# An attention layer with its feed-forward part: fp32r scores in two row tiles, and both row maxima of a step ahead of its score tiles

## The chip, the cores and the metric

One Trainium2 chip, eight cores. Each core computes one sequence of the batch of eight by the same program, and no core talks to another. The metric is the device time of the slowest core in microseconds (us); the median of several runs is what counts.

## What is computed

Each core has x of 512 tokens by 256 features, 16 heads of 16 features:

```python
q, k, v = x @ Wq.T, x @ Wk.T, x @ Wv.T          # split into 16 heads of 16
s = einsum('htd,hsd->hts', q, k) / 4
e = exp(s - max(s, axis=-1))
out = (e @ v) / (sum(e) + 1e-8)
x = layernorm(x + out @ Wo.T + bo)
gate, up = x @ (wg/127).T, x @ (wu/127).T       # 768 hidden
x = layernorm(x + (silu(gate) * up) @ (wd/127).T)
```

## The kernel before

**Scores.** q and k are wanted to nearly fp32. Both are projected with fp32r matmuls (high and low parts of x and of the weights, three products of two feature halves each: six matmuls of 512 columns per 128 output rows, L621), then cut into three bf16 parts (L422, L490 to L499). One head's rows are laid below each other, six blocks of 16 (Q_TERMS, K_TERMS), so that one bf16 matmul over 96 rows gives the whole product. The blocks get there by DMA: function `stack` (L305) issues one transfer per block and operand, 13 on SP's queue and 4 on POOL's, and the first row maximum waits for 11 of them (L640 to L643).

**Row maxima.** For each head and 128 queries a matmul gives 128x512 scores into one of three banks (rm_ps, L646) and DVE reduces them to the negative maximum (L515). A unit is four heads by one half (256) of the queries: eight such tiles. After each unit POOL cuts the maxima into three bf16 parts (L377 to L382), TensorE turns them (L662), DVE copies them (L522), and one DMA on SP's queue writes them as three more rows under q, beside rows of ones under k (L331).

**Scores again, turned.** A second matmul (L682, 99 rows: 96 and the three of the maxima) gives keys by queries with the maximum already taken off, two heads of 256 queries per bank, two banks in turn; ACT takes the exponential (L437). The product with v (and with ones, for the denominator) runs in fp32, four heads side by side in column tiles of 32 (L697), into pv_ps.

**Order.** `build_order` writes one list of events, and each engine executes its own events of it in order. A step s holds two row-maximum tiles of step s, two score tiles of step a = s - LAG (LAG is 8), and every second step the sixteen product matmuls of two earlier steps. Before, a step is score, row maximum, score, row maximum, and then products. Steps 0 to 7 have row maxima only, with a matmul on zeros after each (keep_warm), steps 8 to 31 both, steps 32 to 39 scores and products only. BETWEEN puts the turning, division and output projection of the finished parts between steps; TAIL holds what is behind the last step, mostly the feed-forward part. Before the loop, WARM matmuls on zeros run while the inputs are loaded (L602).

## Time and profile before

| | |
|---|---|
| median of 3 runs | 123.78 us (123.42 to 123.89) |
| profiled execution | 123.51 us |
| its span, slowest core | 121.7 us (cores from 119.7) |
| TensorE busy | 97.2 us, 80% |
| DVE, ACT, POOL busy | 76.1, 55.4, 34.3 us |
| granted clock of TensorE, mean | 0.92 |

The span is the time from the first to the last instruction of that core; 1.8 us of the profiled execution lie outside it. Matmuls are pipelined, so a row's duration of one matmul is longer than the distance to the next.

### The profile page before, as it was taken

How to read it: one execution, taken by the hardware profiler on the slowest of the kernel's cores; microseconds unless marked ns; L12 is line 12 of the kernel's file. 1: busy time of each engine (PE TensorE's matmuls, PEld its weight loads, DVE VectorE, ACT ScalarE, POOL GpSimd, SP SyncE). 2: the span in 40 equal slices, each digit the busy share in tenths (PEclk: the TensorE clock that was granted, in tenths of full speed). 3: DMA queues.
4: the chain of work that ended last, by engine and by line, in shares of the span. 5: the costliest groups of instructions: out<-in, count | busy, mean ns of one | idle time of the engine just before them, and what ended most of it. 6: DMA issues, size and time to landing. Idle time of an engine off the chain costs nothing.

```text
span 121.7 us, 1995 instructions; the slowest of 8 cores (119.7 to 121.7 us)
## 1 busy us (share of the span) xinstructions
PE 97.2 (80%) x737; PEld 58.6 (48%) x737; DVE 76.1 (63%) x151; ACT 55.4 (46%) x105; POOL 34.3 (28%) x75
## 2 busy tenths in 40 slices
PE   6599960009982699999999999999888999899910
PEld 2276840003220343454445444557454799799900
DVE  5555910007996274788877779793631498876672
ACT  4245350000000363767878676685898353355200
POOL 5002599000043300514222130502300006265840
PEclk9999998555999657999999999999999999999995
DMA  2886999999996310050505033060000000000004
GB/s 89 251 152 259 145 120 130 123 109 121 111 111 65 84 51 2 0 130 4 125 12 130 6 71 66 3 128 0 7 0 0 0 5 0 0 0 5 0 2 170
DMA packets 7412, 8.48 MB, mean 70 GB/s; under 512 B 603, under 2 KB 6251, under 8 KB 7403
## 3 DMA queue, kind: packets, MB, share of 16 engines
q1 hardware_dynamic: 4555, 5.47, 28.0%
q0 software_dynamic: 2848, 2.88, 12.5%
q8 instruction: 6, 0.10, 0.4%
q14 instruction: 3, 0.02, 0.1%
HBM read 4.59 MB, written 0.52 MB: 42 GB/s over the span
## 4 chain that ended last, share of the span: by engine, by line
PE 55%; DMA 20%; DVE 10%; ACT 5%; SPq 3%; issue 2%; POOL 1%; POOLq 1%; DVEq 0%; ACTq 0%
PE pv_ps L697 14%; PE sc_ps L682 13%; DMA qk<-parts 10%; PE rm_ps L646 10%; DMA wqk_in<-wqk 5%; DMA qk<-mrows 4%; DVE negmax L515 4%; ACT e L437 3%; PE fi_ps L767 3%; PE rm_ps L784 2%; PE rm_ps L767 2%; PE sc_ps L767 2%; SPq L305 1%; PE sc_ps L735 1%; PE fi_ps L735 1%
## 5 line engine op out<-in xcount | busy, mean ns | idle before, releaser
L515 DVE TENSOR_REDUCE negmax<-rm_ps 128x1 f32<-128x512 f32 x64 | 40.9, 684 | 23.8 <-PE rm_ps L646 23.8
L437 ACT ACTIVATE e<-sc_ps 128x512 f32<-128x512 f32 x60 | 33.6, 598 | 35.2 <-PE sc_ps L682 33.5
L646 PE MATMUL rm_ps<-qk 96*128 96x512 bf16 x64 | 26.9, 420 | 10.1 <-DMA qk<-parts 10.1
L682 PE MATMUL sc_ps<-qk 99*128 99x256 bf16 x120 | 23.9, 288 | 4.8 <-DMA qk<-mrows 3.3
L682 PEld LDWEIGHTS sc_ps<-qk 99*128 99x128 bf16 x120 | 9.2, 100 | 18.2 <-ACT e L437 8.2
L697 PE MATMUL pv_ps<-e,v 128*32 128x256 f32 x256 | 17.9, 396 | 0.0
L377 POOL TENSOR_TENSOR mparts<-negmax,zeros 128x8 bf16<-128x8 f32 x8 | 1.5, 193 | 48.6 <-DVE negmax L515 48.6
L646 PEld LDWEIGHTS rm_ps<-qk 96*128 96x128 bf16 x64 | 6.7, 105 | 15.6 <-issue 11.7
L697 PEld LDWEIGHTS pv_ps<-e,v 128*32 128x32 f32 x256 | 6.8, 112 | 8.2 <-issue 5.0
L402 POOL TENSOR_TENSOR hl<-hf,hh 128x512 fp32r<-128x512 f32 x6 | 7.8, 1294 | 4.7 <-ACT hh L409 4.6
L654 PE MATMUL fi_ps<-zeros 128*128 128x512 bf16 x18 | 7.6, 430 | 0.0
L396 POOL TENSOR_TENSOR veps<-mv,eps_ln 128x2 f32<-128x2 f32 x4 | 0.9, 216 | 18.1 <-DVE mv L585 18.0
L305 POOL DMA_DIRECT2D qk<-parts x4 | 2.3, 580 | 9.8 <-ACT parts L409 8.5
L409 ACT ACTIVATE hh<-hf 128x512 fp32r<-128x512 f32 x6 | 3.8, 630 | 2.7 <-DVE hf L562 2.7
L409 ACT ACTIVATE oT<-pv_ps 128x256 f32<-128x256 f32 x8 | 3.1, 383 | 3.6 <-PE pv_ps L697 3.5
L602 PE MATMUL rm_ps<-zeros 128*128 128x512 bf16 x7 | 3.2, 630 | 1.2 <-DVE zeros L468 1.2
L409 ACT ACTIVATE wqkh<-wqk_in 128x256 fp32r<-128x256 f32 (+1 forms) x3 | 1.4, 483 | 4.9 <-DMA wqk_in<-wqk 4.9
L621 PE MATMUL fi_ps<-xh,wqkh 128*128 128x512 f32 x4 | 2.5, 633 | 1.3 <-ACT wqkh L409 1.3
L522 DVE COPY mrows<-rm_ps 16x256 bf16<-16x256 bf16 x8 | 2.2, 270 | 2.1 <-PE rm_ps L662 2.1
L593 DVE TENSOR_SCALAR x<-res,mv,rstd 128x256 f32<-128x256 f32 x4 | 2.4, 645 | 1.6 <-POOL rstd L398 1.6
L482 DVE TENSOR_TENSOR wqkl<-wqk_in,wqkh 128x256 fp32r<-128x256 f32 (+1 forms) x3 | 1.5, 512 | 2.7 <-ACT wqkh L409 2.7
L581 DVE BATCH_NORM_STATS2 stats<-res 128x6 f32<-128x256 f32 x8 | 3.0, 410 | 0.0
(161 smaller groups left out, 168.9 us busy)
## 6 DMA issues: line engine op xcount, KB each, us to landing
qk<-parts SPq DMA_DIRECT2D x7, 256.0 KB, 16.2
qk<-parts SPq DMA_DIRECT2D x6, 128.0 KB, 8.2
wgT<-wg POOLq DMA_DIRECT2D x2, 384.0 KB, 4.1
wuT<-wu POOLq DMA_DIRECT2D x2, 384.0 KB, 3.7
wdT<-wd POOLq DMA_DIRECT2D x2, 384.0 KB, 4.1
x_in<-xT SPq DMA_DIRECT2D x2, 256.0 KB, 3.4
wvo_in<-wvo SPq DMA_DIRECT2D x2, 256.0 KB, 5.7
xb<-x_tok SPq DMA_DIRECT2D x1, 512.0 KB, 7.7
```

The lines of the kernel that those rows point to most:

```text
L305: eng.dma_start(qk[DH * row:DH * (row + 1), HM * m:HM * (m + 1), operands, :], parts[:, m, at[0]:at[-1] + 1:max(at[-1] - at[0], 1), :]).th ...
L402: nc.gpsimd.tensor_tensor(h_tiles(hl, half, k), ffn_slot(hf, half, k), h_tiles(hh, half, k).bitcast(F32), ALU.subtract).then_inc(hl_done, 1)
L409: return nc.scalar.activation(dst, src, ACT.Copy)
L437: nc.scalar.activation(flat(e[:, a % RING, 2 * b:2 * b + 2, :]), score_bank(2 * a + b)[0], ACT.Exp, scale=DH ** -0.5).then_inc(exp_done, 1)
L515: nc.vector.tensor_reduce(negmax[:, u % 2, i // 4, i % 4:i % 4 + 1], rm_ps[:, n % RM_BANKS, :], AX.X, ALU.max, negate=True).then_inc(rm_fr ...
L581: last = nc.vector.bn_stats(stats[:, n, t, :], res[:, half, t, :])
L602: mm(rm_ps[:, 0, :], zeros[:, 0:P], zeros[:, :], start=True, stop=True)
L646: mm(rm_ps[:, n % RM_BANKS, :], qs[0:KQ, h, t * P:(t + 1) * P], ks[0:KQ, h, :], start=True, stop=True).then_inc(rm_full, 1)
L654: mm(fi_ps[:, 0, :], zeros[:, 0:P], zeros[:, :], start=True, stop=True)
L682: last = mm(bank[:, j * TH:(j + 1) * TH], ks[0:KM, h, kt * P:(kt + 1) * P], qs[0:KM, h, TH * half:TH * (half + 1)], start=True, stop=True)
L697: last = mm(pv_ps[VC * j:VC * (j + 1), 0:TH], v1[:, kt, 4 * quad + j, :], e[:, a % RING, j, :], start=(kt == 0), stop=(kt == TT - 1), tile ...
L767: last = mm(ffn_banks(half, k)[which][:, i * TH:(i + 1) * TH], (wgT, wuT)[which][:, c, g * P:(g + 1) * P], part[:, half, c, :], start=(q = ...
```

## The change

The scores' operands become fp32r: one high and one low part each, three blocks of 16 rows (low and high, high and high) instead of six bf16 blocks. 48 rows fit in half of the array's rows, so half of the heads lie at partition 0 and half at partition 64 (`rows_of`), and a step's two row-maximum tiles belong to different halves, as do its two score tiles. The rows of the first four heads (slots 0 and 1) come straight out of the projection: the weights are copied four times side by side (own_h, own_l), and DVE makes the low block by subtracting the copied high part. The second four heads' rows are picked by matmuls with 0/1 matrices (`select`). Only the third and fourth four heads are stacked by DMA: 16 issues on SP and 8 on POOL, 64 KB each. The projections of these parts and of v move into the row-maximum steps (AFTER, BETWEEN 8 to 10), keep_warm goes, WARM doubles. The order of units changes (UNIT_ORDER: both halves of the first heads first). A step is now two row maxima, then two score tiles, with a third score bank. The three rows of the maxima go by two DMAs per unit, and ACT copies them. Loads are reordered; x's first half goes on ACT's queue and two feed-forward loads are issued early by POOL. Division is done per four heads, and part of the second half's output projection moves from TAIL into steps 35 to 38.

```diff
+GROUPS = 2
...
+ROWS = 64
+KQ = 3 * DH
+KM = KQ + 3
...
-SP_STACKS = (((0, Q_ONLY), (1, Q_ONLY), (3, Q_ONLY), (4, BOTH), (3, K_ONLY), (1, K_ONLY), (0, K_ONLY)),
-             ((2, BOTH), (3, BOTH), (4, BOTH), (1, BOTH), (5, BOTH), (0, BOTH)))
-POOL_STACKS = ((2, Q_ONLY), (5, Q_ONLY), (2, K_ONLY), (5, K_ONLY))
...
+HIGH_STACKS = [(block, which, group) for block, which in ((0, 0), (1, 0), (1, 1), (2, 1)) for group in range(GROUPS)]
+LOW_STACKS = [(block, which, group) for block, which in ((Q_LOW, 0), (K_LOW, 1)) for group in range(GROUPS)]
+UNIT_ORDER = ((0, 0), (1, 0), (0, 1), (0, 2), (0, 3), (1, 1), (1, 2), (1, 3))
+FFN_LOADS, EARLY_LOADS = 6, 2
...
-WARM = 7
+WARM = 14
...
+AFTER = {
+    1: [("low", 1), ("project", 2, 0)],
+    3: [("project", 2, 1)],
+    5: [("select", 0), ("select", 1)],
+    7: [("low", 2), ("select", 2)],
+    9: [("project", 3, 0)],
+    11: [("select", 3)],
+    13: [("project", 3, 1)],
+    15: [("low", 3), ("values", 0)],
+}
...
 BETWEEN = {
+    8: [("values", 1)],
+    9: [("values", 2)],
+    10: [("values", 3)],
+    17: [("output_weights",)],
     13: [("turn_o", 0, 0)],
-    17: [("turn_o", 0, 1)],
-    21: [("turn_o", 0, 2)],
-    25: [("turn_o", 0, 3), ("divide", 0, 0, 4)],
-    28: [("turn_att", 0, 0), ("turn_att", 0, 1)],
-    29: [("split_att", 0, 0), ("split_att", 0, 1)],
-    31: [("out_proj", 0, 0), ("out_proj", 0, 1)],
-    36: [("stats", 0), ("apply", 0), ("turn_x1", 0), ("split_x1", 0), ("turn_o", 1, 0)],
-    39: [("turn_o", 1, 1), ("turn_o", 1, 2)],
+    14: [("divide", 0, 0)],
+    17: [("turn_o", 1, 0)],
+    18: [("divide", 1, 0)],
+    21: [("turn_o", 0, 1)],
+    22: [("divide", 0, 1)],
+    25: [("turn_o", 0, 2)],
+    26: [("divide", 0, 2)],
+    24: [("output_weights",)],
+    29: [("turn_o", 0, 3), ("divide", 0, 3)],
+    31: [("turn_att", 0, 0), ("turn_att", 0, 1)],
+    32: [("split_att", 0, 1)],
+    33: [("out_proj", 0, 0), ("out_proj", 0, 1), ("turn_o", 1, 1)],
+    34: [("divide", 1, 1)],
+    35: [("stats", 0), ("apply", 0), ("turn_att", 1, 0)],
+    36: [("split_att", 1, 0), ("turn_x1", 0), ("split_x1", 0)],
+    37: [("out_proj", 1, 0), ("turn_o", 1, 2)],
+    38: [("divide", 1, 2)],
 }
...
-    ("divide", 1, 0, 3), ("gate", 0, 0), ("turn_o", 1, 3), ("divide", 1, 3, 4), ("turn_att", 1, 0), ("up", 0, 0),
-    ("split_att", 1, 0), ("tanh", 0, 0), ("turn_att", 1, 1), ("pg", 0, 0), ("out_proj", 1, 0), ("split_att", 1, 1),
+    ("gate", 0, 0), ("turn_o", 1, 3), ("divide", 1, 3), ("up", 0, 0), ("turn_att", 1, 1),
+    ("tanh", 0, 0), ("pg", 0, 0), ("split_att", 1, 1),
...
-        if s == 0:
-            order.append(("keep_warm", 2))
         for b in range(2):
-            if 0 <= a < RM_STEPS:
-                order.append(("score", a, b))
...
                 order.append(("rowmax", n))
-                if a < 0:
-                    order.append(("keep_warm", 1))
+                order += AFTER.get(n, [])
                 if n % TILES_U == TILES_U - 1:
                     order.append(("split_max", n // TILES_U))
...
+                    if n // TILES_U == 7:
+                        order.append(("output_weights_low",))
+                    if n // TILES_U >= UNITS - TT:
+                        order.append(("add_bias", n // TILES_U - (UNITS - TT)))
...
                 if n >= TILES_U and n % TILES_U == 2:
                     order.append(("turn_max", n // TILES_U - 1))
+        if 0 <= a < RM_STEPS:
+            order += [("score", a, 0), ("score", a, 1)]
         if 0 <= a - PVLAG < RM_STEPS and (a - PVLAG) % 2:
             order += [("product", a - PVLAG - 1), ("product", a - PVLAG)]
...
-            return u // QUADS, u % QUADS
+            return UNIT_ORDER[u]
...
-            return u, 4 * quad + i % 4, HT * half + i // 4, i
...
+            return k // 2, 1 - k % 2, (sc_ps, fi_ps)[k // 2][:, k % 2, :]
...
+            third = fi_ps[:, 1, :] if n < RING_DONE else rm_ps[:, 2, :]
+            return (sc_ps[:, 0, :], sc_ps[:, 1, :], third)[n % 3]
...
-            at = [3 * which + (Q_TERMS, K_TERMS)[which][row] for which in chosen]
-            eng.dma_start(qk[DH * row:DH * (row + 1), HM * m:HM * (m + 1), operands, :],
-                          parts[:, m, at[0]:at[-1] + 1:max(at[-1] - at[0], 1), :]).then_inc(done, 16)
+        def stack(eng, done, n, block, which, group):
+            low = block == (Q_LOW, K_LOW)[which]
+            eng.wait_ge(pl_done if low else ph_done, n)
+            first = ROWS * which + 2 * DH * group
+            eng.dma_start(qk[ROWS * group + DH * block:ROWS * group + DH * (block + 1), 2 * n:2 * n + 2, which, :].bitcast(F32),
...
-            for k in range(2):
-                sp.dma_start(x_in[:, k, :], xT[:, k, :]).then_inc(x_landed[k], 16)
-                m, operands = W_CUTS[k]
-                sp.dma_start(wqk_in[:, m, operands], wqk[:, m, operands]).then_inc(wqk_landed[k], 16)
+            sp.dma_start(wqk_in[:, 0], wqk[:, 0]).then_inc(wqk_landed[0], 16)
+            sp.dma_start(x_in[:, 1, :], xT[:, 1, :]).then_inc(x_landed[1], 16)
+            sp.dma_start(wqk_in[:, 1], wqk[:, 1]).then_inc(wqk_landed[1], 16)
+            sp.dma_start(wqk_in[:, 2:4], wqk[:, 2:4]).then_inc(wqk_landed[2], 16)
             sp.dma_start(wvo_in[:, 0], wvo[:, 0]).then_inc(wv_landed, 16)
-            m, operands = W_CUTS[2]
-            sp.dma_start(wqk_in[:, m, operands], wqk[:, m, operands]).then_inc(wqk_landed[2], 16)
             sp.dma_start(wvo_in[:, 1], wvo[:, 1]).then_inc(wo_landed, 16)
+            sp.dma_start(bo_rows[:, :], bo.broadcast_to([P, D])).then_inc(bo_landed, 16)
             sp.dma_start(xb[:, :, :], x_tok).then_inc(tok_landed, 16)
...
-            sp.dma_start(bo_rows[:, :], bo.broadcast_to([P, D])).then_inc(bo_landed, 16)
-            sp.wait_ge(ones_done, 1)
-            sp.dma_start(ks[KQ:KM, :, :], ones[:, :].unsqueeze(1).broadcast_to([3, H, T])).then_inc(ones_in, 16)
-            for m in range(MT):
-                for move in SP_STACKS[m]:
-                    stack(sp, m, *move, stacked[m])
+            for move in HIGH_STACKS[:5]:
+                stack(sp, stacked[0], 2, *move)
             for u in range(UNITS):
                 half, quad = unit(u)
...
+                sp.wait_ge(mrow_done, u + 1)
+                if u == 0:
...
+                for group in range(GROUPS):
+                    first = ROWS * group + KQ
+                    sp.dma_start(qs[first:first + 3, 2 * quad:2 * quad + 2, TH * half:TH * (half + 1)].bitcast(F32),
+                                 mrows[6 * group:6 * group + 6, u % 2, :].bitcast(F32)).then_inc(mrow_in[u], 16)
+                if u == 0:
+                    for move in HIGH_STACKS[5:] + LOW_STACKS:
+                        stack(sp, stacked[0], 2, *move)
+                elif u == 1:
+                    for move in LOW_STACKS:
+                        stack(sp, stacked[1], 3, *move)
...
-            for move in POOL_STACKS:
-                stack(pool, 0, *move, pool_stacked)
...
-                    nc.gpsimd.tensor_tensor(mrest[:, k], m, part[0], ALU.subtract).then_inc(m_step, 1)
+                    nc.gpsimd.tensor_tensor(rest, m, part[0], ALU.subtract).then_inc(m_step, 1)
                     pool.wait_ge(m_step, 2 * u + 2)
-                    nc.gpsimd.tensor_tensor(part[2], mrest[:, k], part[1], ALU.subtract).then_inc(m_split, 1)
-                    if u < TT:
...
+                    if u == 0:
+                        pool.wait_ge(chosen_done, 4)
+                        write_ones(pool, slice(2, SLOTS), ones_in[1])
+                    elif u == 1:
+                        for move in HIGH_STACKS:
+                            stack(pool, pool_stacked, 3, *move)
+                elif event[0] == "output_weights_low":
...
+            act.dma_start(x_in[:, 0, :], xT[:, 0, :]).then_inc(x_landed[0], 16)
+            act.wait_ge(wqk_landed[0], 16)
+            for c in range(CT):
+                copy(by_head(own_h, c),
+                     four_times(wqk_in[:, 0], c)).then_inc(own_h_done, 1)
+            act.wait_ge(x_landed[1], 16)
+            copy(xh[:, 1, :], x_in[:, 1, :]).then_inc(xh_done[1], 1)
+            act.wait_ge(wqk_landed[1], 16)
+            copy(wqkh[:, 1], wqk_in[:, 1]).then_inc(wqkh_done, 1)
+            for k in range(4):
+                act.wait_ge(rows_full, k + 1)
+                copy(high[:, k, :], own_rows(k)[2]).then_inc(high_done, 1)
+                if k == 1:
+                    act.wait_ge(wqk_landed[2], 16)
+                    copy(wqkh[:, 2:4], wqk_in[:, 2:4]).then_inc(wqkh_done, 1)
+            act.wait_ge(part_full, 1)
+            copy(parts[:, 0, 0, :], part_bank(1)).then_inc(ph_done, 1)
+            act.wait_ge(wv_landed, 16)
+            copy(wvoh[:, 0], wvo_in[:, 0]).then_inc(wvoh_done, 1)
...
                     half, quad = unit(u)
                     act.wait_ge(pv_done, STEPS_U * (u + 1))
...
+                    nc.scalar.activation(oT[:, half, quad, :], pv_ps[:, 0:TH], ACT.Identity, bias=eps_rows[:, 1:2]).then_inc(ot_done, 1)
+                elif event[0] == "turn_max":
...
+            terms = [(own_h, xh), (own_h, xl), (own_l, xh)]
+            for c in range(CT):
+                for k in range(4):
+                    slot, which, bank = own_rows(k)
...
-            warmed = False
+                            pe.wait_ge(own_h_done if w is own_h else own_l_done, c + 1)
+                        last = mm(bank, own_columns(w, c, slot, which), x[:, c, :], start=(c == 0 and n == 0),
+                                  stop=(c == CT - 1 and n == len(terms) - 1))
+                    if c == CT - 1:
+                        last.then_inc(rows_full, 1)
...
+                for i, (w, x) in enumerate(terms):
+                    if w is wqkh:
+                        pe.wait_ge(wqkh_done, min(n, 2))
+                    else:
...
+                if event[0] == "project":
+                    n, c = event[1:]
+                    if c == 0:
+                        pe.wait_ge(rows_done, n - 1)
+                    project(n, c)
+                elif event[0] == "low":
+                    n = event[1]
+                    if n == 1:
+                        pe.wait_ge(minus_done, 1)
+                    pe.wait_ge(ph_done, n)
+                    mm(part_bank(n), minus_ident[:, :], parts[:, n - 1, 0, :], start=False, stop=True,
+                       skip_group_check=True).then_inc(low_full, 1)
...
+                    slot, which, bank = chosen_rows(k)
+                    if k == 0:
...
+                elif event[0] == "values":
...
+                        pe.wait_ge(chosen_done, 4)
+                    last = split_product(v_bank(t // 2)[:, (t % 2) * D:(t % 2 + 1) * D],
+                                         [lambda c, x=x, t=t: x[:, c, t * P:(t + 1) * P] for x in (xh, xl)],
...
+                    if event[1] == 2:
+                        pe.wait_ge(rows_done, 4)
                     if n >= RM_BANKS:
...
                     if kt == 0 and b == 0:
-                        pe.wait_ge(mrow_in[u], 16)
...
+                        pe.wait_ge(mrow_in[u], 16 * GROUPS)
+                    n = 2 * a + b
+                    bank = score_bank(n)
...
+                        pe.wait_ge(exp_done, n - 2)
+                    if RING_DONE <= n < RING_DONE + 3 and n % 3 == 2:
...
+                        slot = 2 * quad + j
+                        last = mm(bank[:, j * TH:(j + 1) * TH], ks[rows_of(b, KM), slot, kt * P:(kt + 1) * P],
+                                  qs[rows_of(b, KM), slot, TH * half:TH * (half + 1)], start=True, stop=True)
```

## Rows read from the trace of the kernel before

**Rows 1.** The page: the span, and the granted clock of TensorE by slices, in tenths.

```profile
span 121.7 us, 1995 instructions; the slowest of 8 cores (119.7 to 121.7 us)
...
PEclk9999998555999657999999999999999999999995
```

**Rows 2.** The chain that ended last: start us, us, what.

```profile
14.67 12.36 DMA qk<-parts
...
27.16 0.59 PE rm_ps L646
...
30.34 4.88 DVE negmax L515 x8
...
35.44 5.03 DMA qk<-mrows
...
40.59 0.59 PE sc_ps L682 x2
...
56.59 1.00 PE pv_ps L697 x16
...
63.18 1.00 PE pv_ps L697 x16
...
95.45 1.11 PE fi_ps L767 x8
...
115.77 0.76 DVE res L574 x2
```

**Rows 3.** The timeline from 0 to 15 us: start us, us, engine, line, operation.

```profile
1.20 3.17 PE L602 MATMUL rm_ps<-zeros 128*128 128x512 bf16 x7 [1.20 <-DVE zeros L468]
...
3.48 0.43 DVE L473 CAST xh<-x_in 128x512 fp32r<-128x512 f32 x1 [0.87 <-DMA x_in<-xT]
...
5.09 0.42 ACT L409 ACTIVATE wqkh<-wqk_in 128x256 fp32r<-128x256 f32 x1 [3.07 <-DMA wqk_in<-wqk]
...
8.77 0.63 PE L621 MATMUL fi_ps<-xl,wqkh 128*128 128x512 f32 x1
...
9.20 0.63 PE L621 MATMUL fi_ps<-xh,wqkl 128*128 128x512 f32 x1
...
12.30 0.39 PE L621 MATMUL sc_ps<-xl,wqkh 128*128 128x512 f32 x1
...
12.53 0.39 PE L621 MATMUL sc_ps<-xh,wqkl 128*128 128x512 f32 x1
```

**Rows 4.** Groups by line and form: busy us, mean ns, idle before, releaser.

```profile
L515 DVE TENSOR_REDUCE negmax<-rm_ps 128x1 f32<-128x512 f32 x64 | 40.9, 684 | 23.8 <-PE rm_ps L646 23.8
L437 ACT ACTIVATE e<-sc_ps 128x512 f32<-128x512 f32 x60 | 33.6, 598 | 35.2 <-PE sc_ps L682 33.5
...
L490 DVE TENSOR_TENSOR rest<-sc_ps,parts 128x512 f32<-128x512 f32 x2 | 1.3, 682 | 0.0
```

**Rows 5.** The timeline from 56.5 to 63.3 us, one turn of the loop.

```profile
59.07 0.70 SPq L331 DMA_DIRECT2D qk<-mrows  x1
...
59.60 0.38 PE L646 MATMUL rm_ps<-qk 96*128 96x512 bf16 x1
...
59.91 1.07 PE L697 MATMUL pv_ps<-e,v 128*32 128x256 f32 x16
...
60.91 0.39 PE L682 MATMUL sc_ps<-qk 99*128 99x256 bf16 x2
...
61.14 0.38 PE L646 MATMUL rm_ps<-qk 96*128 96x512 bf16 x1
...
61.40 2.30 ACT L437 ACTIVATE e<-sc_ps 128x512 f32<-128x512 f32 x4 [0.90 <-PE sc_ps L682]
...
62.11 0.13 PEld L682 LDWEIGHTS sc_ps<-qk 99*128 99x128 bf16 x2 [0.54 <-DMA qk<-mrows]
```

**Rows 6.** Busy us by stage, loop and after it: PE, PEld, DVE, ACT, POOL, clock, DMA.

```profile
50.00:63.18 13.18, 12.82 (x124) 6.18 (x128) 10.45 (x19) 9.62 (x20) 4.23 (x13) 1.00 0.27 62
...
83.60:94.20 10.60, 9.67 (x113) 5.29 (x111) 3.34 (x11) 9.18 (x20) 1.32 (x5) 1.00 0.01 2
```

481 lines of the change are left out of this document (275 added, 206 removed).

## Prediction

> **What bounds the kernel now.** I read the clock and span first, then the chain of waits, then the timeline of the head and of one turn of the loop, and last the groups for the price of one instruction. The span is 121.7 us and TensorE's granted clock is full but for two stretches, near 25 to 33 us and near 40 to 47 us [rows 1]; both follow a time in which TensorE had nothing to do.
>
> The chain divides the span into five stretches [rows 2]. Up to 27.16 us the first row maximum waits, 12.36 us of that for the stacking transfers alone. From 27.16 to 40.59 only row maxima run: DVE takes eight of them in 4.88 us, a pace of 0.61 (one lasts 0.684 from start to end [rows 4]), and at the end the first score tile waits 5.03 us for the maxima's own transfer. From 40.59 to 83.6 both tiles run. There products begin at 56.59 and again, four steps later, at 63.18: 6.59 us per four steps, TensorE busy 12.82 of 13.18 us [rows 6]. From 83.6 to 95.45 only scores and products remain, and ACT is busy 9.18 of 10.60 us there [rows 6]. From 95.45 feed-forward matmuls follow each other to the residual at 115.77 and the end.
>
> One turn of the loop [rows 5]: sixteen products take 1.00 us (59.91 to 60.91). Two score matmuls take 0.23 (60.91 to 61.14), and ACT starts their exponential 0.49 us after they began. Four exponentials last 2.30, 0.575 each. ACT had been idle for 0.90 before. So the loop is TensorE's, with a pause of ACT behind each group of products.
>
> **The head.** Removed: the wait for eleven stacks. In its place stand 24 own-row matmuls and six of the first projection, all of 512 columns. Such a matmul follows the one before after 0.43 us at 1.2 GHz and after 0.23 at 2.4 (8.77 to 9.20, 12.30 to 12.53) [rows 3]. Operands: x's first half was in use at 3.48 and the first weights, second in SP's queue, at 5.09 [rows 3]; first in their queue I take them at 4.0, between the two. ACT then makes two copies of 512 columns (0.60 each, as its exponential of that size [rows 4]) and DVE four subtractions (0.68 [rows 4]), ready to 5.8 for the first feature half and 7.2 for the second. The fourteen warming matmuls start at 1.20 and take 0.43 each while the clock is low, as seven took 3.17 [rows 3]; cold throughout they end at 7.2. In the trace the projections, behind a pause, still run at the low level at 9.20 and at the high one at 12.30. Now the warming runs into them without a pause; I take it that the clock is full at 5.4 (an estimate, between the two ends below), so the last four warming matmuls run at 0.23: end 6.4. Then 24 x 0.23 = 5.5 gives 11.9, six more give 13.3, and the first row maximum starts at 13.2 instead of 27.16: minus 14.0. If the clock stays low up to there it is 7.2 + 30 x 0.43 = 20.1, the bound on one side; on the other, operands and clock as early as seen give 12.2.
>
> **Row-maximum steps.** DVE first turns four own rows (0.68 each, the last two behind ACT's copies), so its first reduction is at about 14.0. Sixteen reductions are 9.8 us. TensorE has 16 row maxima and, moved in, twelve projection matmuls, three low, eight select and six of v: 1.8 + 23 x 0.23 + 6 x 0.12 = 7.8 us if the two halves of the array overlap, 9.6 if not. It is in order, and each low or select waits for an ACT copy of 0.60, so I add 1.5 for gaps: 25.3 for DVE. The first score tile needs the first unit's maxima: reduced at 18.8, cut by POOL 19.7, turned behind the eleventh row maximum at 20.0, copied by ACT 20.7, then two issues on SP. One issue begun at 59.07 had released TensorE at 62.11, 3.04 later [rows 5]; a second issue adds 0.70: 24.5. SP's queue holds five stacks ahead of it, issued by 20. ACT, with eleven copies, is not late. So scores start at 24.9, 11.7 after the first row maximum against 13.4: minus 1.7. What is next late is the third group's stacks: seven issues of about 0.6 behind the maxima's on SP, to 26.5, landed about 29, wanted at step 12, about 30. The second unit's maxima go behind them, landed about 30 too. POOL's queue issues eight stacks before the third unit's cut, wanted only at 31. These three are covered by about a microsecond, and cost what they are later than that, once.
>
> **The loop.** A score or row-maximum matmul of fp32r costs 0.23 per 512 columns as bf16 does [rows 3, 5]. What is gained is overlap. The nearest rows are the products: sixteen of 256 columns in 1.00 us, 0.0625 each, where one bf16 score matmul of 256 columns takes 0.115 [rows 5]: column tiles do overlap. No row has row tiles. Bounds: a pair of row maxima costs 0.23 (full overlap) or 0.46 (none). I take 0.23. A step then has 0.58 of scores and maxima (the second and third score matmul overlap too) and 0.50 of products, 1.08 against 1.38.
>
> That is not the price of the step, because ACT and TensorE wait for each other. Follow one group of products from its start: 1.00 products; 0.23 the row-maximum pair, which now stands between products and scores; 0.49 until ACT starts; two exponentials 1.15; 0.07 until the next products, which need the second: 2.94 per two steps. The third bank allows score tiles ahead, but the order puts the next pair behind the products. Twice that, 0.25 for the turning of the maxima, which lies in the same gap, and 0.10 because their second transfer comes 4.7 us after turning where 4.5 are given: 6.2 per four steps. The 0.38 copies of the attention rows lie in ACT's gap. DVE needs eight reductions of 0.61 and 0.5 of division, 5.4: it is not the bound. 24 steps at 6.2 per four are 37.2; the first two have no products (minus 0.3), and three v projections of 0.7 add 0.7 beyond cover: 37.6 against 43.0, minus 5.4. Half of what TensorE saves is lost to the position of the pair.
>
> A rule speaks against the row tiles. First the row: between the last row maximum (59.60, whose columns take 0.22) and the products (59.91) lie 0.09 us, and behind the products the scores follow at once [rows 5], so changing from full array to column tiles and back costs 0.09 at most here. The Trainium skill, TensorEngine Tiling (Array Packing), Key Properties, says that changing the tiling mode, other than changing the tile, drains TensorE. By the row nothing is added to the sum; by the rule two changes more for each turning.
>
> **Steps 32 to 40.** Output projection of the first half (twelve matmuls, 1.4 us) moves in here from step 31, with half of the second's (0.7) and 0.4 of turning; a cycle without pair was 1.00 + 0.49 + 1.15 = 2.6 of which TensorE needs 1.9, so 0.7 is hidden each time. I take plus 1.5: 13.3 against 11.85. Bounds plus 0 (all hidden) and plus 2.5 (none).
>
> **Tail.** Six matmuls of output projection and one turning leave it, 0.9 us of a TensorE that is busy nearly throughout; I take minus 0.7, bounds 0 and minus 1.0.
>
> **Sum.** 121.7 - 14.0 - 1.7 - 5.4 + 1.5 - 0.7 = 101.4 us of span. With 1.8 outside it the profiled time is 103.2. The profiled execution was 0.27 below the median, so the median is 103.4, 16% below 123.78.
>
> **Rivals.** *A, the row tiles do not overlap.* The cycle is 3.17, four steps 6.7, the loop 40.6 (+3.0), the row-maximum steps +1.0, the steps behind +0.5: 107.9. For it: no row shows row tiles. Against: column tiles overlap.
> *B, ACT and TensorE do not wait in turn* (the third bank carries ACT over), DVE's 5.4 per four steps rule, loop 32.8: 98.6. For: DVE's and ACT's own work both fit in 5.4. Against: 0.90 us of ACT's idleness in today's turn.
> *C, the maxima's second transfer is late.* One microsecond more per unit, of which 0.2 is slack, over six units: 108.2. For: 5.03 us when it shared the queues with stacks. Against: 3.04 in the quiet loop.
> *D, mode drains.* Four changes more per four steps, each between 0.09 (above) and 0.16 (a matmul pair's 0.38 less its 0.22) [rows 5], over six units 2.2 to 3.8: 106.4. This is the rule above, in this kernel's own durations; against it speaks the missing gap behind the products.
> *E, the clock falls in the loop and the kernel is slower.* TensorE would be busy about 1.18 us of each 1.55, 76%, against 97% now. At 1.2 GHz from step 8 on, products take 2.00, pair 0.43, score to ACT 0.6: 4.25 per cycle, 9.0 per four steps, loop 54.4 (+16.8), steps behind +7: 127.2. It decides once the clock costs over 20.4 us. For: it was half twice in this profile [rows 1]. Against: both times behind idle TensorE, and it stayed full at 9.67 busy of 10.60 [rows 6].
>
> **Chances.** Forecast 0.47 (own range 101 to 105.5), A 0.13, B 0.17, C 0.13, D 0.07, E 0.03. The predicted time is the forecast's. Range 98.5 to 109: it takes in A to D; beyond it are E, a cold head (up to +7) and two rivals at once, together under 0.2. Half a percent, 0.6 us, is about what a measurement can tell from no change; only E is on the other side. Faster 0.96, same 0.01, slower 0.03.
>
> **What would show it.** First row maximum near 13.2 and first exponential near 25.3. Pairs of row maxima starting within 0.05 us of each other (A: 0.23 apart). Products every 2.9 to 3.2 us, ACT idle about 0.6 behind them (B: none). No wait of scores on the maxima's rows beyond 0.3 (C). Granted clock 1.00 from 10 us on (E). The prediction is wrong if a stack or a copy is later in the row-maximum steps than counted: there a dozen in-order waits meet, each hidden by less than a microsecond.

## The result, and the profile after

The changed kernel took 119.84 us (median of four executions, 119.70 to 127.00) against 123.75 for the kernel before on the same chip: ratio 0.969, interval 0.964 to 0.973. The forecast was 103.4, its range 98.5 to 109. The sign was right, the size was not: 3% were gained where 16% were expected. Medians here and below are over all executions; ratios use only those in which no half of the chip's cores ran over 1% longer than the other at a lower clock and whose time is within 1.5% of the kernel's fastest, which is why a ratio can lie below the quotient of two medians.

First the span and mean granted clock of the cores in the profiled execution (127.0 us):

```profile
core 0: 117.3 us, clock 0.823
core 1: 117.4 us, clock 0.824
core 2: 115.8 us, clock 0.940
core 3: 108.5 us, clock 0.987
core 4: 125.2 us, clock 0.834
core 5: 109.6 us, clock 0.987
core 6: 116.6 us, clock 0.828
core 7: 117.2 us, clock 0.827
```

Three kinds of core run one program here. Before, all eight lay between 119.7 and 121.7 us. Cores 3 and 5 had the full clock: 108.5 and 109.6. Cores 0, 1, 6 and 7 stood at 0.82, near 117. Core 4 has the mean of 0.83 too, in another way, and core 2 the same for a shorter time. Their granted clock (last but two of the columns, behind the busy time of PE, PEld, DVE, ACT and POOL), first core 1:

```profile
8.00:10.00 2.00, 2.00 (x11) 1.63 (x10) 0.00 (x0) 0.00 (x0) 2.00 (x6) 1.00 1.02 306
10.00:12.00 2.00, 2.00 (x10) 1.67 (x9) 1.12 (x2) 1.76 (x4) 0.31 (x1) 0.90 0.57 126
12.00:14.00 2.00, 2.00 (x10) 1.37 (x8) 1.69 (x3) 1.03 (x3) 1.28 (x1) 0.81 1.09 295
14.00:50.00 36.00, 35.22 (x228) 20.75 (x228) 25.72 (x43) 21.82 (x41) 12.05 (x31) 0.81 0.31 73
```

Then core 4:

```profile
34.00:36.00 2.00, 0.58 (x6) 0.54 (x6) 0.53 (x2) 0.53 (x2) 1.27 (x5) 0.95 0.46 111
36.00:74.00 38.00, 38.00 (x224) 19.83 (x226) 20.35 (x36) 19.66 (x39) 6.08 (x18) 0.50 0.20 44
```

Core 1 falls to 0.81 while TensorE is busy without a gap, in the matmuls that make the rows of the first heads (own_h, own_l; own-row matmuls below), and keeps that to the end. Core 0 beside it falls within the same microsecond, cores 6 and 7 together at 14; the granted clock of 0.81 occurs nowhere in the trace of before. Core 4 falls to half clock, the lower of the two levels, behind a wait for stacks, and stays there for 38 us, TensorE busy in all of them:

```profile
35.42 0.50 PE L827 MATMUL rm_ps<-qk 48*128 48x512 f32 x2 [2.01 <-DMA qk<-parts]
```

In each of the four executions two pairs of neighbours (0 and 1, 2 and 3, 4 and 5, 6 and 7) stood at 0.82 to 0.83, up to 118.1 us of span. The metric is the slowest core, so in three of the four it reads these cores: 118.0 and the 1.8 outside the span give 119.8. In the profiled one it reads core 4.

Core 3 is the one to hold against the forecast. Its head, timeline (beside [rows 3]):

```profile
1.20 5.87 PE L732 MATMUL rm_ps<-zeros 128*128 128x512 bf16 x14 [1.20 <-DVE zeros L608]
...
5.45 0.43 DVE L623 CAST xh<-x_in 128x512 fp32r<-128x512 f32 x1 [2.63 <-DMA x_in<-xT]
...
6.52 1.39 DVE L628 TENSOR_TENSOR own_l<-wqk_in,own_h 128x512 fp32r<-128x512 f32 x2
6.71 0.58 PE L750 MATMUL sc_ps<-xh,own_h 128*128 128x512 f32 x1
7.13 0.40 PE L750 MATMUL sc_ps<-xl,own_h 128*128 128x512 f32 x1
7.40 0.47 PE L750 MATMUL sc_ps<-xh,own_l 128*128 128x512 f32 x1
7.71 0.40 PE L750 MATMUL sc_ps<-xh,own_h 128*128 128x512 f32 x1
...
13.94 0.50 PE L827 MATMUL rm_ps<-qk 48*128 48x512 f32 x2
...
26.67 0.41 PE L867 MATMUL sc_ps<-qk 51*128 51x256 f32 x4
```

And its chain from there (beside [rows 2]):

```profile
15.95 0.43 PE rm_ps L827 x2
16.38 0.89 PE sc_ps L763 x3
...
30.02 4.25 DMA qk<-parts
...
38.61 1.00 PE pv_ps L884 x16
39.61 0.47 PE rm_ps L827 x2
40.08 0.69 DVE negmax L650
40.82 0.50 PE rm_ps L827
41.55 1.00 PE pv_ps L884 x16
...
48.05 1.00 PE pv_ps L884 x16
...
67.53 1.04 PE pv_ps L884 x16
69.97 1.82 PE fi_ps L921 x12
72.45 1.00 PE pv_ps L884 x16
```

By stages, us, core 3 in both kernels:

| stage | before | forecast | after |
|---|---|---|---|
| to the first row maximum | 27.16 | 13.2 | 13.94 |
| from there to the first score | 13.43 | 11.7 | 12.73 |
| loop (24 steps) | 43.0 | 37.6 | 40.2 |
| steps 32 to 40 | 11.85 | 13.3 | 15.55 |
| tail | 26.25 | 25.55 | 26.05 |

The head's gain is there: the 12.36 us of stacking transfers in front of the first row maximum are gone, and scores begin 13.9 us earlier. That is more than the whole gain of this core, 13.2 us. The loop turns in 6.50 us (41.55 to 48.05) instead of 6.59, where 6.2 were forecast. Its stage is 2.8 shorter, but 1.4 of that is the first half's output projection, which moved into steps 32 to 40; the two stages together are 0.9 longer than before (part of the second half's projection came into them from the tail as well). Each stage is longer than forecast; together they make 7.1 us. The turn of the loop, timeline (beside [rows 5]):

```profile
52.54 0.50 PE L827 MATMUL rm_ps<-qk 48*128 48x512 f32 x2
52.87 0.41 PE L867 MATMUL sc_ps<-qk 51*128 51x256 f32 x4
53.07 2.48 DVE L650 TENSOR_REDUCE negmax<-rm_ps 128x1 f32<-128x512 f32 x4
53.12 0.39 PE L827 MATMUL rm_ps<-qk 48*128 48x512 f32 x1
53.38 1.09 ACT L566 ACTIVATE e<-sc_ps 128x512 f32<-128x512 f32 x2 [0.80 <-PE sc_ps L867]
53.82 0.50 PE L827 MATMUL rm_ps<-qk 48*128 48x512 f32 x1 [0.31 <-DVE negmax L650]
```

### The profile page after: what moved, and what is told of

It is laid out like the page before. It is cut to its first block, busy times and chain, and to the rows that moved or that the text cites. A ratio compares the mean times of both kernels' runs of the same rounds, so it can differ in the third digit from the quotient of the medians.

```text
span 125.2 us, 2092 instructions; the slowest of 8 cores (108.5 to 125.2 us)
## 1 busy us (share of the span) xinstructions
PE 112.5 (90%) x755; PEld 71.3 (57%) x755; DVE 73.6 (59%) x151; ACT 64.3 (51%) x123; POOL 42.1 (34%) x95
## 3 DMA queue, kind: packets, MB, share of 16 engines
q0 software_dynamic: 3104, 2.98, 10.8%
## 4 chain that ended last, share of the span: by engine, by line
PE 73%; DMA 8%; DVE 6%; SPq 4%; ACT 3%; issue 2%; POOL 1%; POOLq 1%; DVEq 0%
PE pv_ps L884 17%; PE rm_ps L827 16%; PE sc_ps L867 7%; DMA qk<-parts 4%; SPq L373 4%; DMA x_in<-xT 4%; PE fi_ps L955 3%; PE sc_ps L763 3%; PE fi_ps L867 3%; PE fi_ps L895 2%; PE rm_ps L972 2%; PE fi_ps L750 2%; PE sc_ps L750 2%; PE fi_ps L794 2%; PE rm_ps L955 2%
## 5 line engine op out<-in xcount | busy, mean ns | idle before, releaser
L566 ACT ACTIVATE e<-sc_ps 128x512 f32<-128x512 f32 x43 | 24.5, 596 | 14.4 <-PE sc_ps L867 10.3
L827 PE MATMUL rm_ps<-qk 48*128 48x512 f32 x64 | 27.3, 629 | 2.0 <-DMA qk<-parts 2.0
L884 PE MATMUL pv_ps<-e,v 128*32 128x256 f32 x256 | 24.2, 510 | 0.7 <-ACT e L566 0.7
L827 PEld LDWEIGHTS rm_ps<-qk 48*128 48x128 f32 x64 | 10.4, 235 | 17.4 <-issue 8.6
L867 PE MATMUL sc_ps<-qk 51*128 51x256 f32 x86 | 19.0, 368 | 0.0
L867 PEld LDWEIGHTS sc_ps<-qk 51*128 51x128 f32 x86 | 15.8, 250 | 2.2 <-ACT e L566 0.6
L566 ACT ACTIVATE e<-fi_ps 128x512 f32<-128x512 f32 x16 | 9.5, 595 | 8.1 <-PE sc_ps L867 4.5
L867 PE MATMUL fi_ps<-qk 51*128 51x256 f32 x32 | 9.4, 388 | 0.0
L507 POOL TENSOR_TENSOR hl<-wvo_in,hh 128x512 fp32r<-128x512 f32 x6 | 7.8, 1293 | 4.7 <-ACT hh L514 4.6
L867 PEld LDWEIGHTS fi_ps<-qk 51*128 51x128 f32 x32 | 8.3, 274 | 0.6
```

What stands on the lines that cost most here:

```text
L507: nc.gpsimd.tensor_tensor(h_tiles(hl, half, k), ffn_slot(hf, half, k), h_tiles(hh, half, k).bitcast(F32), ALU.subtract).then_inc(hl_done, 1)
L566: nc.scalar.activation(flat(e[:, a % RING, 2 * b:2 * b + 2, :]), score_bank(2 * a + b), ACT.Exp, scale=DH ** -0.5).then_inc(exp_done, 1)
L827: mm(rm_ps[:, n % RM_BANKS, :], qs[rows_of(group, KQ), slot, t * P:(t + 1) * P], ks[rows_of(group, KQ), slot, :], start=True, stop=True).t ...
L867: last = mm(bank[:, j * TH:(j + 1) * TH], ks[rows_of(b, KM), slot, kt * P:(kt + 1) * P], qs[rows_of(b, KM), slot, TH * half:TH * (half + 1 ...
L884: last = mm(pv_ps[VC * j:VC * (j + 1), 0:TH], v1[:, kt, 4 * quad + j, :], e[:, a % RING, j, :], start=(kt == 0), stop=(kt == TT - 1), tile ...
```

## The experiments

Each ran beside the kernel before on its own chip (medians there 123.48 to 123.94). Full-clock span means the median span of all cores of all executions whose mean granted clock was 0.98 or more; it takes most of the clock's accidents out. For the changed kernel it was 109.0 on the first chip (13 cores). A pair is counted where two neighbours both have a mean near 0.82 or below.

**One cost undone at a time.** The warming as before:

```diff
-WARM = 14
+WARM = 7
```

> The changed kernel with 7 instead of 14 warming matmuls. In the changed kernel four to six of the eight cores are granted 0.81 of the clock from about 11 us to the end (spans 117 to 118 us), the others 1.00 (108.5). Theory S (a step): TensorE goes from matmuls on zeros at the full clock straight to the projections, and that step brings the lower grant; with 7 it pauses and begins the projections at the half clock, as the kernel before did, so all cores stay at 1.00: the projections take about 2 us more, spans near 110.5, time near 112. Theory L (load held over the loop): the fall comes from what the cores do for tens of us, so it comes a little later or at the same place, and the time is 119 to 121.

Measured: 116.63 us (112.38 to 133.90, six executions), ratio 0.914 (0.903 to 0.925); full-clock span 109.7. One execution had a pair at 0.82, two had a single core below 0.80. The ratio rests on two of the six executions.

The pair of row maxima given up, new number format kept (score, row maximum, score, row maximum):

```diff
         for b in range(2):
+            if 0 <= a < RM_STEPS:
+                order.append(("score", a, b))
...
-        if 0 <= a < RM_STEPS:
-            order += [("score", a, 0), ("score", a, 1)]
```

> The changed kernel with the step's order as in the kernel before: score, row maximum, score, row maximum. If the position of the pair is what costs (forecast: the pair stands between products and scores, and ACT waits 0.8 us), four steps at the full clock fall from 6.50 towards 6.0 and the time by 2 to 4 us. If the pair and the four score matmuls only overlap when issued in this order (two halves side by side), four steps become longer, 6.6 to 7.0, and the time rises by 1 to 4 us. Both read on a core with clock 1.00.

Measured: 115.96 us (112.02 to 117.72, four executions); full-clock span 107.35, 1.65 us shorter; the loop takes 6.30 per four steps. Two of the four executions had a pair. Not all of the order's worth is gained: at three new units scores on core 3 now wait 0.69, 0.71 and 0.45 us for the maxima's rows.

Overlap taken away from the pair: both row maxima of a step in the same half of the array's rows.

```diff
-            group, g, t = 1 - i % 2, i // 2 % 2, i // 4
+            group, g, t = 1 - i // 2 % 2, i % 2, i // 4
```

> The changed kernel with a step's two row maxima in the same half of the array's rows (heads of one group one after the other), so that they cannot overlap; all else the same. If the halves overlap as the forecast took it, the pair costs 0.23 us more in the loop and four steps at the full clock rise from 6.50 to about 6.9, the span by 2 to 3 us. If they did not overlap, nothing changes (within 0.3 us).

Measured: 126.16 us (113.46 to 149.89, six executions, three with pairs, one with a core at 0.65); full-clock span 111.6 (35 cores), 2.6 us longer; loop 6.72. Core 3, timeline, start in the first column: the two row maxima of a step now start 0.33 apart, and what overlaps is a row maximum and a score, or a step's second row maximum and the next step's first (the third line):

```profile
46.66 0.49 PE L827 MATMUL rm_ps<-qk 48*128 48x512 f32 x1
46.67 0.50 PE L867 MATMUL fi_ps<-qk 51*128 51x256 f32 x2
46.99 0.41 PE L827 MATMUL rm_ps<-qk 48*128 48x512 f32 x2
47.23 0.40 PE L867 MATMUL sc_ps<-qk 51*128 51x256 f32 x2
```

So the row tiles do overlap, and rival A is out. The 2.6 us are what the overlap within a step's pair is worth; the overlap that is left was not taken away, so this run doesn't test the 4.5 that A's price gave all of it.

**The kernel before with the longer warming.**

```diff
-WARM = 7
+WARM = 14
```

> The kernel before with 14 warming matmuls, so its projections begin at the full clock with no pause, but its wait for the stacks stays. Theory S (a step from zeros at full clock to projections): some cores are granted 0.81 from about 11 us on, perhaps lifted again by the wait for the stacks. Theory L (load held over tens of us): granted clock as before, and the time within 1.5 us of 123.8, a little less because the projections are ahead.

Measured: 124.27 us, ratio 1.002 (0.998 to 1.006). In three of ten executions a pair of neighbours had a mean clock of 0.78 to 0.79 and the time was 131.5 us or more; with the warming of seven there was none in 13 beside it, nor in any of its 61 executions on all chips. The pairs do not need fp32r operands or row tiles.

**The clock, on another chip.** The changed kernel unaltered:

> The changed kernel unaltered, on the chip of the next three. Theory S (continuous TensorE work from matmuls on zeros into the projections at the full clock makes pairs of neighbouring cores fall to 0.81): most executions have one or more pairs at 0.81 to 0.83 and the time is 117 to 120. Rival H (it was the chip of the first measurement): few pairs fall here, and the time is near 111 to 113.

Measured: 123.78 us (111.91 to 129.73, six executions); no pair with a mean of 0.82 in any; full-clock span 108.8. But four executions had a single core with a mean of 0.80 to 0.875. The profiled one, core 1, its scores and then its windows:

```profile
54.65 0.38 PE L867 MATMUL fi_ps<-qk 51*128 51x256 f32 x1 [0.62 <-DMA qk<-mrows]
```

```profile
53.00:56.00 3.00, 2.07 (x19) 1.07 (x21) 2.28 (x4) 1.84 (x4) 1.67 (x6) 0.89 0.08 17
56.00:59.00 3.00, 3.00 (x17) 1.26 (x9) 1.05 (x2) 1.70 (x4) 0.57 (x1) 0.50 0.57 104
59.00:80.00 21.00, 20.25 (x123) 11.11 (x123) 9.66 (x18) 11.07 (x22) 4.12 (x11) 0.50 0.03 6
```

Behind two waits, 0.31 and 0.62 us, TensorE drops to half clock and is there for the whole of 56 to 80 us. Cores 6 and 7 of the same execution stood at 0.81 together from about 14 to 17 us, TensorE busy 2.67 and 3.00 of the 3.00, and had the full clock again from 17.5 to 50; both spans are 108.6. Three kernels more on that chip. WARM 7, the interleaved order, and the last three high stacks of the third group on POOL's queue:

```diff
+            for move in HIGH_STACKS[5:]:
+                stack(pool, early_stacked, 2, *move)
...
-                    for move in HIGH_STACKS[5:] + LOW_STACKS:
+                    for move in LOW_STACKS:
```

> Three edits together: 7 warming matmuls; score, row maximum, score, row maximum as the order of a step; and three of the third group's stacks issued by POOL behind its v weights instead of by SP behind the maxima's rows. Theory: the order gives 1.2 us over the loop (6.30 against 6.50 per four steps), the stacks 1 to 1.5, the warming keeps the clock: cores at the full clock near 106 us, time 108 to 111, below every other kernel here. Rival: the stacks only move the wait (maxima's rows of the second unit), then 110 to 113.

Measured: 111.94 us (110.88 to 115.73, six executions), ratio 0.900 (0.894 to 0.906), one core in 48 below 0.93.

The low parts of x, and those of the weights of the first four heads' q and k, set to zero, so that their products are left out of the result:

```diff
-            nc.vector.tensor_tensor(xl[:, 0, :], x_in[:, 0, :], xh[:, 0, :].bitcast(F32), ALU.subtract).then_inc(xl_done, 1)
+            nc.vector.tensor_tensor(xl[:, 0, :], x_in[:, 0, :], x_in[:, 0, :], ALU.subtract).then_inc(xl_done, 1)
...
-                                        by_head(own_h, c).bitcast(F32),
+                                        four_times(wqk_in[:, 0], c),
```

> The changed kernel with 14 warming matmuls and every instruction kept, but the low parts of x and of the first heads' weights are zero (x minus x instead of x minus its high part), so two of three projection matmuls have a zero operand. It leaves out the low-order correction. Theory P (pairs fall because of what the array draws, not of how busy its instructions keep it): pairs at 0.81 become rare, time 110 to 113. Rival (busy time alone counts): as the unaltered kernel, 117 to 120.

Measured: 112.87 us (110.52 to 129.61, six executions), ratio 0.898, one execution with two slow cores (0.797 and 0.858). No core of its profiled execution stands at 0.81, where two cores of the unaltered kernel's did for 3 us. That is one execution against one, and neither kernel had a pair by its mean on this chip, so it does not settle what makes the pairs.

The three stacks alone on POOL, WARM 14 and the order as changed:

> The changed kernel with three of the third group's stacking transfers issued by POOL, which is idle there, before the maxima's rows, instead of by SP behind them. On a core at the full clock TensorE waits 0.9 us for stacks at step 12 in the changed kernel and DVE 1.3 for TensorE. If SP's queue is the cause, the wait at step 12 ends and the span at full clock falls from 108.5 by 0.8 to 1.7 us; if something else is late next (the second unit's maxima), by under 0.4.

Measured: 111.57 and 111.67 us (two executions); full-clock span 108.9. In the unaltered kernel's profiled execution on this chip the stacks had cost at most 0.29 us on a core, so little was to be gained. Here too two neighbours, cores 4 and 5, were at 0.81 from about 14.3 to 17.2 us, TensorE busy in all of it, and back at full clock behind it.

**The gaps of the loop and of the drain.** Output projection of the first half split over steps 33 and 35:

```diff
-    33: [("out_proj", 0, 0), ("out_proj", 0, 1), ("turn_o", 1, 1)],
+    33: [("out_proj", 0, 0), ("turn_o", 1, 1)],
...
-    35: [("stats", 0), ("apply", 0), ("turn_att", 1, 0)],
+    35: [("out_proj", 0, 1), ("stats", 0), ("apply", 0), ("turn_att", 1, 0)],
...
+    38: [("divide", 1, 2), ("turn_x1", 0), ("split_x1", 0)],
```

> The changed kernel with the first half's output projection split: six of its twelve matmuls stay in step 33, six go to step 35 with the statistics behind them, and the turning and splitting of the first normalised half go from step 36 to 38. In the changed kernel the products of steps 32 and 34 are 4.92 us apart at the full clock, where the kernel before had 2.56. If the twelve matmuls in one gap are the cause, that distance falls to about 4.2, the next one rises by at most 0.3, and the span falls by 0.4 to 0.8 us. If the wait for the last maxima's rows and the changes between full array and row tiles are, it stays above 4.7.

Measured: 115.00 and 122.10 us (two executions, two pairs in the second). On core 0 the distance of the products fell as expected, 4.92 to 4.22 us (66.47 to 70.69), and was lost again two groups of products on:

```profile
77.17 0.36 PE L921 MATMUL rm_ps<-wvoh,atth 128*128 128x256 f32 x1 [1.97 <-DVE attl L670]
```

The second half's projection now waits for its operand's low part on DVE; full-clock span 110.5 (seven cores), no gain. Then `turn_o` directly behind `turn_max`, to save mode changes (changes between row tiles, column tiles and the full array):

```diff
+TURNED = {13: [("turn_o", 0, 0)], 17: [("turn_o", 1, 0)], 21: [("turn_o", 0, 1)], 25: [("turn_o", 0, 2)], 29: [("turn_o", 0, 3)]}
...
                     order.append(("turn_max", n // TILES_U - 1))
+                    order += TURNED.get(s, [])
```

> The changed kernel with the turning of the attention rows put directly behind the turning of the maxima (steps 13 to 29), so that TensorE changes between row tiles and the full array twice less in four steps. Rival D of the prediction (each change costs): four steps at the full clock fall from 6.50 us to 6.2 to 6.35, the span by 0.7 to 1.5 us. If changes cost nothing, the turning only moves ahead of the score tiles and waits for ACT's copy: 6.5 to 6.7.

Measured: 113.67 and 126.43 us (two executions, a pair in the second); the loop got slower, 6.90 per four steps, full-clock span 110.8. The scores behind the two turnings come later, ACT with them, and TensorE then waits 0.27 for ACT. What two changes less would be worth by themselves doesn't show here. The second transfer of the maxima on POOL's queue:

```diff
-                for group in range(GROUPS):
+                for group in range(1):
...
+                    pool.wait_ge(mrow_done, u + 1)
+                    pool.dma_start(qs[ROWS + KQ:ROWS + KQ + 3, 2 * quad:2 * quad + 2, TH * half:TH * (half + 1)].bitcast(F32),
+                                   mrows[6:12, u % 2, :].bitcast(F32)).then_inc(mrow_in1[u], 16)
```

> The changed kernel with the second of the two transfers of the maxima's rows issued by POOL, beside the first on SP, not behind it. Rival C of the prediction (the second transfer is late): the score tiles no longer wait at the start of a unit and four steps fall from 6.50 to 6.3 us. If that transfer is hidden at this pace (theory: it is, since ACT is waited for first), four steps stay at 6.50 within 0.05, and POOL's own stacks delay the second unit's rows by up to 1 us.

Measured: 134.16 us (130.54 to 138.37, four executions). The loop kept its 6.50, so rival C is out there. What it broke is the first score, which waits on all eight cores, 2.67 to 3.35 us. POOL on core 5, timeline:

```profile
24.85 1.12 POOL L386 DMA_DIRECT2D qk<-ones  x2 [2.54 <-ACT qk L521]
25.96 0.54 POOL L491 DMA_DIRECT2D qk<-mrows  x1
```

The transfer stands behind the rows of ones, which POOL issues 2.54 us after its last work, when ACT is done, and is itself issued at 25.96. In the changed kernel SP issues the second one on this core at 24.30, 1.66 earlier. The first score comes 4.3 us behind the issue (30.30) here and 3.3 behind it (27.56) there. The windows of core 5:

```profile
24.00:30.00 6.00, 3.31 (x16) 1.86 (x16) 3.87 (x6) 1.75 (x3) 4.40 (x11) 0.95 0.41 87
30.00:40.00 10.00, 9.70 (x49) 6.50 (x50) 2.67 (x4) 4.23 (x8) 2.60 (x6) 0.50 0.37 85
```

Behind the wait of 2.73 us it runs at half clock until 73 us. The other seven cores fell to half behind their waits too, for about 7 to 10 us. All of these edits together with WARM 7 and the interleaved order:

> All of: 7 warming matmuls, the order score, row maximum, score, row maximum, and the three edits of this call together. If the terms add: the order 1.2, the turning 1, the projection 0.5, and with the faster order the maxima's rows (there TensorE waits 0.65 for them) 1: 104.5 to 106 on cores at the full clock, time 107 to 109.5. If one wait only gives way to the next: as the kernel with three edits, 110.5 to 112.

Measured: 125.02 us (123.05 to 127.47, six executions), no faster than the kernel before (123.94). The edits do not add: all eight cores of the profiled execution wait 3.37 to 3.76 us for the first maxima's rows and fall to half clock behind it.

**Two by two, on one chip.** The unaltered kernel, WARM 7, the interleaved order, and both.

> The changed kernel unaltered, on one chip with the three that follow it. Cores at a clock of 0.98 or more: median span 108.5 to 109.2, loop 6.50 us per four steps. If the pairs of neighbouring cores at 0.82 belong to the chip, this kernel and the one warmed with seven matmuls show them in about the same share of executions, or neither does; if the length of the full-clock warming makes them, this one shows them and that one shows at most half as many.

> WARM 7 instead of 14, all else as in the changed kernel. Theory 1 (the warming that runs on into the projections brings the 0.82 pairs): at most a quarter of the executions with a pair at 0.82, and the median 3 us or more below the unaltered kernel if that one has pairs in most. Theory 2 (chip alone): as many pairs as the unaltered kernel. At full clock the span is 108.5 to 110: a warming shorter by 3 us runs up to 1 us longer cold in the head.

> Order score, row maximum, score, row maximum again, with 14 warming matmuls. Full-clock span 107.3, 1.5 us under the unaltered kernel, loop 6.30 instead of 6.50 per four steps; pairs at 0.82 as in the unaltered kernel if the warming is what brings them.

> WARM 7 and the interleaved order, stacks as in the changed kernel. If the two effects add: full-clock span 107 to 108 and pairs as with WARM 7. Against the kernel that had POOL issue three stacks as well (ratio 0.900 to before) it should lose nothing: ratio 0.89 to 0.91.

| kernel | median us (executions) | full-clock span | executions with a pair at 0.82 | with a single core below 0.885 |
|---|---|---|---|---|
| unaltered | 111.98 (8) | 108.7 | 1 | 2 |
| WARM 7 | 113.86 (6) | 110.15 | 1 | 1 |
| interleaved | 115.80 (8) | 107.2 | 3 | 0 |
| both | 114.10 (6) | 108.05 | 1 | 0 |

The same unaltered kernel that took 119.84 us on the first chip takes 111.98 here, ratio 0.8975 (0.891 to 0.904), the page of its profiled execution showing full clock to the end:

```profile
span 109.5 us, 2092 instructions; the slowest of 8 cores (107.6 to 109.5 us)
...
PEclk9999999999999999999999999999999999999995
```

At full clock the longer warming is worth 1.45 us in one order and 0.85 in the other (the first kernel with seven gave 0.7), and the pair order costs 1.5 with the long warming and 2.1 with the short. Neither takes the pairs away.

**The last two.** The unaltered kernel with its three stacks on POOL, in eight executions, and that with the interleaved order too, WARM 14 in both.

> The changed kernel with only the three stacks moved to POOL, now with enough executions to count. If the wait for the third group's stacks at step 12 is what drops single cores to half clock in the pair order: no such core in any execution, full-clock span 108.5 to 109, time 111.5 to 112. If the drops come from the maxima's wait in the loop instead: single cores below 0.885 in a quarter to a half of the executions, as in the unaltered kernel (7 of 18 executions so far).

> The interleaved order (score, row maximum, score, row maximum), fourteen warming matmuls, and the last three high stacks of the third group issued by POOL. If the pieces add: no wait for a stack on any core at step 12, no core at half clock for 20 us or more, full-clock span 107 to 107.5, time 110.5 to 112 where no pair of cores stands at 0.82, ratio 0.89 to 0.905. Against it: the maxima's rows are wanted earlier in this order, so short waits of 0.3 to 0.7 us stay, and with them stretches at half clock of a few microseconds; then cores lie at 0.95 and the time is 113 to 116.

Measured: the stacks alone 119.43 us (111.09 to 121.07). No core of the profiled execution waits for a stack, and no single core fell below 0.93, but six of the eight executions have pairs of neighbours at 0.82 to 0.85. With the interleaved order 110.06 us (109.52 to 119.84, seven executions), ratio 0.8865 (0.883 to 0.890); full-clock span 106.7; one execution with a pair. It is the fastest version of the study, 11.4% below the kernel before. How much of that the stacks bring is not separated: the interleaved order without them had 107.2, on another chip. Its page:

```profile
span 108.3 us, 2092 instructions; the slowest of 8 cores (106.0 to 108.3 us)
...
PEclk9999999999999999999999999999999999999997
```

Its remaining waits for the maxima's rows in the loop are 0.60, 0.83 and 0.45 us at three units on core 3, which kept the full clock behind all three.

## Why the prediction was wrong

The miss is 16.4 us: 119.84 against 103.4. In span it is 118.0 against 101.4: 9.5 are clock (118.0 for the slowest core where the full clock gives 108.5) and 7.1 are terms of the sum (108.5 against 101.4); 0.2 were added for the median. Either alone puts the time above the range's 109: 103.4 and 9.5, or 108.5 and 1.8. The chip on which most executions had the full clock bears out the second: 111.98, still 8.6 above the forecast, as there the slowest of eight full-clock cores counts (109.5 in the profiled execution) and not core 3's 108.5.

**The clock (rival E) failed as a step.** I gave it 0.03, in one form: half clock in the loop once TensorE has gaps, deciding at 20.4 us. Two things happened instead. Pairs of neighbours fell to 0.81, while TensorE was busiest, eight pairs in four executions. And single cores fell to half clock behind a short wait. I had argued that the clock falls only behind idle TensorE. That held for the half clock, but the wait in front of it can be short: 2.01 us on core 4, and two of 0.31 and 0.62 on the second chip, where in before the wait of the first score had been 5.03 [rows 2]. The row that I leaned on, full clock at 9.67 busy of 10.60 us [rows 6], did not carry over. That my size for half clock, plus 16.8 for the loop, meets the 16.7 us by which core 4 ended behind core 3 is luck: mine was for a whole loop of 54.4 us, core 4 was at half clock for 38.

Core 4's wait is the one place that the forecast called thin: the third group's stacks, wanted at step 12 with about a microsecond of cover, a lateness that costs "what they are later than that, once". The four cores of the profiled execution that did not stand at 0.81 waited 0.86, 1.04, 1.56 and 2.01 us there. The first two kept the clock behind it; the last two fell to half, core 2 for some 7 us (it had also been there from about 10 to 13 us), core 4 for 38. So a late stack can cost the clock behind it on top of itself. With the stacks on POOL the wait was gone on all eight cores, in two profiles, and so were single cores with a mean below 0.885: none in ten executions, where the unaltered kernel had them in seven of 18. That fits, but does not prove the stacks to be the cause: the chips differ in part, and on the second chip, where the profiled execution's stacks cost at most 0.29 us, single cores fell in four of six, the profiled one behind a wait for the maxima's rows. Nor does a short wait always bring it: 0.83 us in the fastest kernel did not.

**First row maximum, 13.94 instead of 13.2.** Three small terms. I took full clock from 5.4 us, so that the warming ends at 6.4; its matmuls kept the slow pace to the end and the first own-row matmul starts at 6.71: 0.3. The first own-row matmuls start 0.42, 0.27 and 0.31 apart, only the following ones 0.23: 0.3, in part because the third needs own_l, whose low part DVE begins to make at 6.52. And 0.1 lies between the last projection and the row maximum. x's first half was in use at 5.45, not 4.0, which the warming hid.

**First score, 12.7 behind it instead of 11.7.** TensorE is in order, and in the chain each pair of row maxima takes 0.43 until the next full-array matmul starts (15.95 to 16.38), where I counted 0.23 for a pair. The same happens wherever row tiles stand between full-array matmuls; more on it below.

**The loop, 40.2 instead of 37.6.** Overlap came as forecast: two score matmuls of different halves start within 0.01 us of each other, a pair and its four scores take 0.58 (52.54 to 53.12), and ACT idles 0.80 where I said 0.6. One of the two cycles is 2.94 (38.61 to 41.55), the very figure forecast, but by luck, as the chain is another. By the profile not ACT closes it but DVE: 1.00 of products, 0.47 of row-maximum pair, 0.69 for DVE to free a bank, a gap of 0.05, 0.50 for the next pair, 0.23 of scores. I had called DVE no bound because its sum of 5.4 fits. It binds through a bank: pairs take two of three. No run changes DVE's reduction alone, so this is read from the trace and not tried. The other cycle is 3.56, where 3.26 was left for it. It is TensorE's own, with two turnings (of the maxima and of the attention rows), each of which breaks a pair, with a mode change on either side. Per four steps 6.50 against 6.2, over six units 1.8 us; 0.86 more are the wait of step 12.

The rule that I set aside, that changing the tiling mode drains TensorE (the Trainium skill, TensorEngine Tiling (Array Packing), Key Properties), stands better than I let it. Behind the products the pair now takes 0.33 until the scores start (52.54 to 52.87), where I counted 0.23 for it, and 0.43 before a turning. The same-half kernel shows both prices side by side: a row maximum directly behind products takes 0.33 until the next (46.66 to 46.99), and that next one, behind other row tiles, 0.23 until the scores (46.99 to 47.23, allowing for rounding). Rival D's price of 2.2 to 3.8 over the loop is nearer to the 1.8 than the nothing that I took, though no run takes the mode changes away alone. I had overruled the rule with a row that I misread: "behind the products the scores follow at once" hides in the merged row that the last product starts at 60.60 and the first score at 60.91, 0.31 behind it, where groups of four products follow each other every 0.22. So 0.1 of the 1.00 that I booked as products was such a change already.

**Steps 32 to 40, 15.55 instead of 13.3.** Twelve matmuls of output projection, 1.82 us, follow the wait for the maxima's rows in one gap: products stand 4.92 apart (67.53 to 72.45), not 2.6. I had hidden 0.7 per cycle; nothing was hidden in this one. Against before the stage grew by 3.7, where my upper bound was 2.5. Moving half of the projection away moved the wait, not the end.

**Tail, 26.05 instead of 25.55.** Within its bounds.

**The rivals.** A is rejected by the starts within 0.01 us and by the same-half kernel, B by ACT's 0.80 of idleness, C by the loop that stayed at 6.50. What stays open is the pairs. The same kernel had them in four of four executions on one chip, in one of eight and, but for the 3 us at 0.81, in none of six on others; with the stacks moved, in six of eight on a fourth. With the warming of 14 they came more often than with seven: three of ten against none of 13 for the kernel before, and 23 of 67 against four of 30 for all others together. But chips and orders are mixed in the last count, and on the chip of the two by two table it was four of 16 against two of 12. The cause isn't settled.

## What to carry to other kernels

Where a change fills TensorE from the first microsecond on all cores, price the lower granted clock as a forecast of its own: the slowest core sets the time, and one pair at 0.82 takes back 9 of the 12 us that this change brings at full clock (123.75 against 111.98). A wait of half a microsecond to two with TensorE idle is not priced by its length alone, as the half clock behind it may last for 24 or 38 us. Another queue can take such a transfer, but only one that is idle there: for the stacks the wait went, for the maxima's rows it rose to 2.67 us and more on every core. Look for the gain where it comes from: on a full-clock core the shorter head gives all of it here, and the overlapping row tiles leave the loop's turn almost as it was. And a loop whose engines each fit in the period can still be set by two engines that hand a bank to each other; follow the bank, not the sums.
